# Second pass of a normalised convolution block: other groups of chunks, VectorE normalises, ScalarE copies the seeds, another order between the passes

**Trace summary.** How to read it: one execution, slowest core, us unless ns; L and a number is a source line. 1 busy time by engine, 2 the same in 40 slices (tenths; PEclk the granted TensorE clock), 3 DMA queues, 4 the chain that set the end, 5 groups by cost and what they waited for, 6 DMA issues and landing times.

```text
span 2689.4 us, 41045 instructions
## 1 busy us (share of the span) xinstructions
PE 2520.8 (94%) x13892; PEld 1356.8 (50%) x13892; DVE 2414.3 (90%) x3895; ACT 2218.9 (83%) x2722; POOL 1626.4 (60%) x740
## 2 busy tenths in 40 slices
PE   1999999999999999999998989999999999999998
PEld 0555555555555555555554444444444444444444
DVE  7898988989898888989857999999999999999998
ACT  4777777787777778777774999999999999999998
POOL 2666666666666666666662555555555555555554
PEclk9999999999999999999999999999999999999999
DMA  8999999999999999999993899999999999999997
GB/s 281 262 281 278 278 283 279 276 281 276 278 279 286 276 277 278 276 279 278 284 270 111 337 378 386 387 376 385 380 388 390 374 388 388 377 380 379 382 386 296
DMA packets 706255, 853.94 MB, mean 318 GB/s; under 512 B 472800, under 2 KB 562016, under 8 KB 706144
## 3 DMA queue, kind: packets, MB, share of 16 engines
q1 hardware_dynamic: 706144, 852.55, 97.9%
HBM read 470.81 MB, written 264.24 MB: 273 GB/s over the span
## 4 chain that ended last, share of the span: by engine, by line
PE 52%; ACT 22%; DVE 9%; DMA 8%; issue 5%; POOL 2%; SPq 1%; DVEq 0%; ACTq 0%
PE ps_all L1054 26%; PE ps_all L1040 9%; PE ps_all L1042 9%; PE ps_all L1041 9%; DMA xbuf<-x 8%; ACT ps_all L956 7%; ACT arena L930 5%; ACT arena L949 4%; DVE arena L683 3%; ACT arena L944 2%; DVE arena L667 2%; ACT y_sb L965 2%; POOL arena L818 2%; DVE arena L678 2%; ACT arena L965 2%
## 5 line engine op out<-in xcount | busy, mean ns | idle before, releaser
L1040 PE MATMUL ps_all<-arena,d_hi 128*128 128x448 f16 x2048 | 730.7, 357 | 94.8 <-DVE ps_all L691 94.8
L1054 PE MATMUL ps_all<-arena 128*128 128x256 f16 (+2 forms) x4480 | 761.0, 321 | 0.7 <-DMA arena<-arena 0.7
L778 POOL TENSOR_TENSOR arena<-xbuf,arena 128x896 f16<-128x896 f32 x224 | 534.7, 2399 | 341.5 <-ACT arena L857 207.9
L1041 PE MATMUL ps_all<-arena,d_hi 128*128 128x448 f16 x2048 | 729.6, 356 | 0.0
L1042 PE MATMUL ps_all<-arena,d_lo 128*128 128x448 f16 x2048 | 729.1, 356 | 0.0
L818 POOL TENSOR_TENSOR arena<-arena 128x896 f16<-128x896 f32 x160 | 302.3, 1890 | 518.4 <-DVE arena L683 518.4
L1054 PEld LDWEIGHTS ps_all<-arena 128*128 128x128 f16 x4480 | 437.9, 98 | 322.9 <-issue 2.4
L842 ACT ACTIVATE xbuf<-xbuf,coef 128x448 f32<-128x448 f32 (+1 forms) x640 | 529.8, 900 | 0.0
L424 DVE BATCH_NORM_STATS2 x_stats<-xbuf 128x6 f32<-128x448 f32 x896 | 488.1, 608 | 9.6 <-DMA xbuf<-x 9.5
L815 POOL TENSOR_TENSOR arena<-arena 128x896 f16<-128x896 f32 x160 | 402.6, 2516 | 43.7 <-ACT arena L944 39.8
L956 ACT ACTIVATE ps_all<-ps_all,bn_b,bn_a 128x448 f32<-128x448 f32 x640 | 420.4, 696 | 8.2 <-PE ps_all L1042 5.3
(11 more groups left out here) (94 smaller groups left out, 2805.9 us busy)
## 6 DMA issues: line engine op xcount, KB each, us to landing
xbuf<-x SPq DMA_DIRECT2D x154, 1792.0 KB, 13.1
out<-xbuf SPq DMA_DIRECT2D x95, 1792.0 KB, 8.9
xbuf<-x SPq DMA_DIRECT2D x140, 896.0 KB, 6.4
y_scratch<-y_sb SPq DMA_DIRECT2D x64, 896.0 KB, 5.9
y_sb<-y_scratch SPq DMA_DIRECT2D x32, 896.0 KB, 10.6
arena<-y_scratch SPq DMA_DIRECT2D x32, 896.0 KB, 12.1
out<-xbuf SPq DMA_DIRECT2D x32, 896.0 KB, 12.0
arena<-arena SPq DMA_TRANSPOSE x128, 9.7
```

Source lines behind the costliest of these rows:

```text
L778: last = p.tensor_tensor(at[:, 1, ct:ct + step], xbuf[:, h, ct:ct + step, unit_cols(u)], at[:, 0, ct:ct + step], ALU.subtract)
L1040: t.matmul(ps, w[0][:, tile], hi, start=(c == 0 and not add), stop=False, skip_group_check=add)
L1041: t.matmul(ps, w[0][:, tile], lo, start=False, stop=False, skip_group_check=add)
L1054: return t.matmul(out, left, right, start=start, stop=False, skip_group_check=True)
```

**Timings so far.**

- median of 3 runs: 2694.59 us (2693.2 to 2694.86)
- profiled execution: 2691.21 us, span 2689.4 us
- PE busy: 2520.8 us (94%)
- DVE busy: 2414.3 us (90%)
- ACT busy: 2218.9 us (83%)
- POOL busy: 1626.4 us (60%)
- DMA packets: 853.94 MB, mean 318 GB/s
- HBM: 470.81 MB read, 264.24 MB written
- xbuf<-x, 1792 KB, issue to landing: 13.1 us, x154
- out<-xbuf, 1792 KB, issue to landing: 8.9 us, x95

**Reference program.**

```python
# x: (32, 512, 56, 56) float32; conv holds 1023 taps
def _gn(v, G=32, eps=1e-5):            # group norm over 16 channels and the image
    ...
    return ((g - m) / jnp.sqrt(s + eps)).reshape(v.shape)

idx = jnp.arange(512)[None, :] + jnp.arange(512)[:, None]
kernel = conv[:, 0, 0][idx]            # (512, 512), constant along anti-diagonals
out = jnp.einsum('bchw,oc->bohw', _gn(x), kernel)
mean, var = ...                        # of out, over axes (0, 2, 3)
out = (out - mean) * jax.lax.rsqrt(var + 1e-5) * gamma + beta   # per channel
return x + jax.nn.relu(out)
```

**Modification.** Six groups of two or three chunks take the place of eight groups of one or two, and a group's reload is issued one group later instead of two. In the first pair the group of parked chunks 5 and 6 is stored first, and their relu and additions come right behind the batch-norm factors. VectorE normalises all four channel blocks of a tile (ScalarE did two of them), and ScalarE makes the two seed copies of a tile (VectorE did). The semaphores `g2_low_ready` and `g2_high_ready` become one. Between the passes VectorE does tile 1's preparation inside the quadratic form, and that of tile 2 after the factors and the parked additions.

```diff
@@ the trips
-TRIPS = ((0, 1), (5, 6), (2, 3), (4,), (7,), (8, 9), (12, 13), (10, 11))
-TRIP_LAG = 2
+TRIPS = ((0, 1, 2), (5, 6), (3, 4), (7, 8, 9), (12, 13), (10, 11))
+TRIP_LAG = 1
...
+    TRIP_SPILLS = [SPILLED.index(l) for l in TRIPS[1] if l in SPILLED]
@@ SyncE
             def pair2(j, first=False, last=False):
-                for q in range(len(TRIPS)):
-                    if first and q == 0:
-                        continue
+                order = [2, 1, *range(3, len(TRIPS))] if first else list(range(len(TRIPS)))
+                for i, q in enumerate(order):
                     store_out(j, q)
                     for l in TRIPS[RESULTS[q][0]]:
                         if l in SPILLED and not last:
                             load_y(j + 1, SPILLED.index(l))
-                    if q >= TRIP_LAG and not (first and q == TRIP_LAG):
-                        k, offset = RESULTS[q - TRIP_LAG]
+                    if i >= TRIP_LAG:
+                        k, offset = RESULTS[order[i - TRIP_LAG]]
                         if not (last and offset == 0):
                             reload_x(j + offset + 1, k)
-                    if q < TRIP_LAG and not first:
-                        k, offset = RESULTS[q - TRIP_LAG + len(TRIPS)]
+                    elif not first:
+                        k, offset = RESULTS[i - TRIP_LAG + len(TRIPS)]
                         reload_x(j + offset, k)
@@ VectorE
                 for ot in range(CT):
+                    if ot == 1:
+                        prepare_next(0, 0, True, False)
                     dve.wait_ge(v_done, ot + 1)
...
-            def normalise_low2(j, r, first):
+            def normalise2(j, r, first):
...
-                for ct in range(CH):
+                for ct in range(CT):
                     last = v.tensor_scalar(g2[:, (NF * j + r) % 2, ct, :], xbuf[:, h, ct, cols(k)], coef[:, h, 0, ct:ct + 1],
                                            coef[:, h, 1, ct:ct + 1], ALU.mult, ALU.add)
-                last.then_inc(g2_low_ready, 1)
+                last.then_inc(g2_ready, 1)
...
-            def seed2(j, r, row, early):
-
-                if not early:
-                    dve.wait_ge(added, CH * (NF * j + r - 2) + row + 1)
-                dve.wait_ge(both2_done, CH * (NF * j + r) + row + 1)
-                v.tensor_copy(bank2(NF * j + r, 2 * row + 1)[:, 0:N], bank2(NF * j + r, 2 * row)[:, 0:N]).then_inc(seeded2, 1)
...
                     if not (first and r < 2):
-                        seed2(before, r_before, 0, first and r < 3)
+                        add_formed(before2, r_before2, 0)
                     if not (first and r < 2):
-                        add_formed(before2, r_before2, 0)
-                    if not (first and r == 1):
                         prepare_next(j, r, first, last)
-                    if not (first and r < 1):
-                        seed2(before, r_before, 1, first and r < 3)
                     if not (first and r < 2):
                         add_formed(before2, r_before2, 1)
...
                     if first and r == 0:
+                        quadratic_form()
+                        batch_coefficients()
+                        for spill in TRIP_SPILLS:
+                            for half in range(2):
+                                add_spilled(j, spill, half)
                         prepare_next(j, 1, first, last)
-                        quadratic_form()
-                        seed2(j, 0, 0, first)
-                        batch_coefficients()
@@ ScalarE
-            def normalise_high2(j, r, first):
...
-                for ct in range(CH, CT):
-                    last = a.activation(g2[:, (NF * j + r) % 2, ct, :], xbuf[:, h, ct, cols(k)], ACT.Identity,
-                                        bias=coef[:, h, 1, ct:ct + 1], scale=coef[:, h, 0, ct:ct + 1])
-                last.then_inc(g2_high_ready, 1)
+            def coefficients_for(j, r):
+                l = FORMED[r]
+                if r == 0 or FORMED[r - 1] // NCH != l // NCH:
+                    fetch_coefficients(2 * j + l // NCH, l // NCH)
+
+            def seed2(j, r, row, early):
+
+                if not early:
+                    act.wait_ge(added, CH * (NF * j + r - 2) + row + 1)
+                act.wait_ge(both2_done, CH * (NF * j + r) + row + 1)
+                a.copy(bank2(NF * j + r, 2 * row + 1)[:, 0:N], bank2(NF * j + r, 2 * row)[:, 0:N]).then_inc(seeded2, 1)
...
                     if first and r == 2:
                         act.wait_ge(bvar_ready, 1)
                         a.activation(b_std[:, :], b_var[:, :], ACT.Sqrt).then_inc(bstd_ready, 1)
+                        seed2(j, 0, 0, first)
+                        act.wait_ge(bn_ready, 1)
+                        seed2(j, 0, 1, first)
+                        for r0 in range(NF):
+                            relu_spilled(j, r0, TRIP_SPILLS)
+                        relu(before2, r_before2, 0)
+                    if not (first and r < 2):
+                        seed2(before, r_before, 0, first and r < 3)
                     make_sum_hi2(j, r, first)
-                    if first and r == 2:
-                        act.wait_ge(bn_ready, 1)
-                    if not (first and r < 2):
+                    if not (first and r < 3):
                         relu(before2, r_before2, 0)
                     if not (last and r == NF - 1):
-                        normalise_high2(j + (r + 1) // NF, (r + 1) % NF, first and r + 1 < NF)
+                        coefficients_for(j + (r + 1) // NF, (r + 1) % NF)
                     make_hi2(j, r)
                     if not (first and r < 2):
+                        seed2(before, r_before, 1, first and r < 3)
                         relu(before2, r_before2, 1)
```

More of the change, by code:

```diff
@@ L65, in conv_block_kernel @@
     TRIP_OF = {l: trip for trip, ls in enumerate(TRIPS) for l in ls}
+    TRIP_SPILLS = [SPILLED.index(l) for l in TRIPS[1] if l in SPILLED]
     RESULTS = [(len(TRIPS) - 1, -1)] + [(trip, 0) for trip in range(len(TRIPS) - 1)]
-    assert sorted(TRIP_OF) == list(range(U)) and TRIPS[-1] == tuple(FORMED[-2:])
+    assert sorted(TRIP_OF) == list(range(U)) and set(FORMED[-2:]) <= set(TRIPS[-1])
     assert all(ls[0] // NCH == ls[-1] // NCH for ls in TRIPS)
@@ L223, in conv_block_kernel @@
         coef2_ready = sem("coef2_ready")
-        g2_low_ready = sem("g2_low_ready")
-        g2_high_ready = sem("g2_high_ready")
+        g2_ready = sem("g2_ready")
         hi2_ready = sem("hi2_ready")
@@ L611, in prepare2 @@
                     dve.wait_ge(lo_turned[i], 16 * B)
-                normalise_low2(0, 0, True)
+                normalise2(0, 0, True)
                 dve.wait_ge(sum_lo_ready, DIRECTS * B)
@@ L663, in normalise_low2 @@
                     dve.wait_ge(lo2_ready, NF * j + r - 1)
+                    dve.wait_ge(lo3_ready, NF * j + r - 1)
                 dve.wait_ge(coef2_ready, 2 * j + h + 1)
                 dve.wait_ge(*x_arrival(j, l))
-                for ct in range(CH):
+                for ct in range(CT):
                     last = v.tensor_scalar(g2[:, (NF * j + r) % 2, ct, :], xbuf[:, h, ct, cols(k)], coef[:, h, 0, ct:ct + 1],
                                            coef[:, h, 1, ct:ct + 1], ALU.mult, ALU.add)
-                last.then_inc(g2_low_ready, 1)
+                last.then_inc(g2_ready, 1)
             def sum_x2(j, r, first):
                 n = NF * j + r
-                dve.wait_ge(g2_low_ready, n + 1)
-                dve.wait_ge(g2_high_ready, n + 1)
+                dve.wait_ge(g2_ready, n + 1)
                 if not (first and r < 2):
@@ L712, in prepare_next @@
                 if not (last and r == NF - 1):
-                    normalise_low2(j + (r + 1) // NF, (r + 1) % NF, first and r + 1 < NF)
+                    normalise2(j + (r + 1) // NF, (r + 1) % NF, first and r + 1 < NF)
                     sum_x2(j + (r + 1) // NF, (r + 1) % NF, first and r + 1 < NF)
@@ L721, in pair2 @@
                     r = FORMED.index(l)
-                    before, r_before = j + (r - 1) // NF, (r - 1) % NF
                     before2, r_before2 = j + (r - 2) // NF, (r - 2) % NF
                     if not (first and r < 2):
-                        seed2(before, r_before, 0, first and r < 3)
+                        add_formed(before2, r_before2, 0)
                     if not (first and r < 2):
-                        add_formed(before2, r_before2, 0)
-                    if not (first and r == 1):
                         prepare_next(j, r, first, last)
-                    if not (first and r < 1):
-                        seed2(before, r_before, 1, first and r < 3)
                     if not (first and r < 2):
                         add_formed(before2, r_before2, 1)
-                    if r + 1 in ADD_AT and not (first and r < 2):
+                    if r + 1 in ADD_AT and not (first and ADD_AT[r + 1] in TRIP_SPILLS):
                         add_spilled(j, ADD_AT[r + 1], 0)
```

(50 more changed lines are left out.)

**Predicted.** VectorE, ScalarE and DMA were all taken as nearly full, compute and traffic in balance. A gain of 18 us in the second pass plus 7 us between the passes, together 25 us, gave 2670 us, range 2635 to 2702.

**Effect.** The edit cost 2.8% of the run time.

The changed kernel takes 2769.11 us (median of 4 runs, 2768.2 to 2769.66) against 2694.65 us before in the same comparison: ratio 1.0281, 95% interval 1.0269 to 1.0293. It is 74.5 us slower; the profiled execution took 2768.2 us, its span is 2766.3 us.

A forecast was written before the change was run, and what follows sets the result against it.

The forecast's parts named there:

- VectorE gets 2.7 us per pair shorter: Second pass: VectorE swaps twenty seed copies for twenty cheaper normalisations per pair; 43 us in all were VectorE the only bound.
- ScalarE gets 3.7 us per pair shorter: Second pass: ScalarE loses twenty normalisations of 0.705 us per pair and gains twenty copies of 0.52 us.
- Compute and traffic are in balance: Second pass: a pair's 29.4 MB at 384 GB/s take 76.4 us, just the time of a pair.
- traffic gives way a little: Second pass: longer rows and earlier reloads let 1.1 of the 2.7 us per pair count, 18 us.
- Larger groups and earlier reloads help: Second pass: rows of at least 3584 bytes and earlier reloads ease the traffic, within the 18 us counted.
- The strongest way to the other side: Second pass: groups of three make traffic bursty, 2 us more stall per pair, about 2720 us; chance of slower 0.23.
- The first store goes near 1466 us instead of 1480: Between the passes: parked chunks 5 and 6 come first, so the first store goes earlier; 7 us counted, not 14.

**Why the prediction was wrong.**

The main cause: the change gave VectorE two more normalisations per tile, and in the traces these don't run while GpSimd runs. VectorE's instructions on SBUF operands and GpSimd's two subtractions of a tile take turns; end to end they were 7.47 us of a tile before and are 8.31 us after. That is 8.4 us for the ten tiles of a pair, less 3.9 us per pair that the kernel before lost, mostly waiting for x, and the changed one doesn't: a pair went from 76.9 to 81.4 us and the program from 2694.65 to 2769.11 us. With GpSimd's subtractions cut to half their columns, and not one instruction of VectorE changed, the changed kernel took 2633.2 us. And with the new groups and the seed copies on VectorE, the kernel took 2667.56 us when ScalarE did two of the four normalisations and 2769.0 us when VectorE did all four.

- *VectorE gets 2.7 us per pair shorter: twenty seed copies of 0.62 us out, twenty normalisations of 0.485 us in.* This step failed, and with it the forecast. The durations were read rightly, and VectorE's own work did get shorter: where it is not held up, its starts of one tile with a parked addition add up to about 7.08 us before and 6.83 after (an estimate: 7.47 and 8.31 us less the delays behind GpSimd, 0.39 and 1.48 us). What the step put at nothing is the time in which VectorE stands still inside its recorded durations, and that grew by 1.1 us per tile. The copies, PSUM to PSUM, ran while GpSimd had its turn: with them put back on VectorE, on top of all forty normalisations, the kernel took 2769.0 us, so taking them away had saved nothing. The normalisations, SBUF to SBUF, lengthened the row of turns by 0.84 us per tile. Beside the sum of VectorE's work there should have been a second one, of VectorE's SBUF instructions plus GpSimd's. The 420.5 us (in 998 us of the pass) in which GpSimd waited for VectorE looked harmless, since GpSimd was busy for only 60% of the span; but while GpSimd was busy, most of VectorE was not free.
- The Trainium skill, in "SBUF — State Buffer", section "Who interferes with whom", states that VectorE and GpSimd share a pair of SBUF ports as an exclusive lock, that a VectorE instruction with two SBUF inputs contends with a GpSimd instruction that reads SBUF, as a `tensor_scalar` in a two-port mode does with GpSimd, and that one with at most one SBUF input outside these modes doesn't. The traces agree: the parked addition, with two SBUF inputs, was recorded at 1.09 us with GpSimd idle and at 1.99 us when it came behind GpSimd, while the addition with one input in PSUM stayed at 1.08 us; four normalisations took 1.78 us with GpSimd idle and 2.35 us behind it.
- *ScalarE gets 3.7 us per pair shorter.* The sign held, the size was 2.4 us: its busy time in 333 us fell from 317 to 288 us, which is 72.7 and 70.3 us per pair. It was worth nothing, since ScalarE wasn't what a tile waited for.
- *Compute and traffic are in balance, since the 29.4 MB of a pair at 384 GB/s take just the 76.4 us of a pair, and traffic gives way a little.* The working shows no limit: the 384 GB/s are these same bytes over this same time. The rate was 395 GB/s with the new groups in the kernel before and 405 in the changed kernel with GpSimd's subtractions halved. Both move the new groups' longer rows (673,408 packets in place of 706,144), so what the old groups could have reached is not shown. What the traces show of the kernel before are the turns, 73.0 us per pair, and 3.9 us on top, mostly waiting for x.
- *Larger groups and earlier reloads help.* Right, but the gain was hidden. The groups alone in the kernel before took 2667.56 us, 24.9 us off; the old groups in the changed kernel took 2769.5 us, none. The strongest way to the other side that I named, bursts of traffic with 2 us more stall per pair, is not what happened: in the changed kernel no engine waits for x from 1480 us on in any row of its waits. (By its own terms it gives 2727 us, not the 2720 that I wrote.)
- *The first store goes near 1466 us instead of 1480.* It went at 1461.6 us. I had counted 7 us of it as time won. With the old order of the stores in the changed kernel the first one went at 1483.8 us and the total was the same within 0.4 us: the earlier start of the traffic was worth nothing here, where the engines set the pace. At the low part of the second pair's first tile the changed kernel is 5.6 us late (1535.0 against 1529.5 us), so a gain of 7 us is not to be seen there. What the new order of the compute engines between the passes is worth by itself was not measured.

**What to carry to other kernels.**

When work is to move between engines, sort VectorE's instructions by where their operands lie: in this case those with all operands in SBUF belonged in one sum with GpSimd's instructions, while those out of PSUM ran beside GpSimd and were free as long as they fitted into its turn. An instruction whose mean duration differs from stretch to stretch on the same shape may be waiting inside its record, so an engine that reads 99% busy may be blocked for a part of it; look at its shortest instance and at who ends just before it ends. And a change made of several parts is best timed by parts: here one part was worth 25 us and lay buried under another that cost more.

**What the runs showed that was not expected.**

VectorE's busy time holds its blocked time, and it could be refilled without loss: with the seed copies back on VectorE, 153 us of copies went into 998 us of the pass, and the total stayed at 2769.0 us against 2769.11. And a DMA share of 0.99 did not show that the traffic set the pace: the kernel before moved 384 GB/s at that share, and the changed kernel with GpSimd's subtractions halved moved 405 at 1.02, with longer rows. Whether more than 384 GB/s was to be had with the old rows is not shown.
